# An LSTM over 128 steps on one core: z by column halves, pairs of steps that share banks, and the last two steps' x multiplied directly

## The chip, the cores and the metric

The kernel runs on one core of a Trainium2 chip (trn2). The metric is the device time of one execution in microseconds. Three runs of the kernel before took 665.70, 665.75 and 666.59 us, median 665.75. The engines are TensorE (PE; PEld is its weight load), VectorE (DVE), ScalarE (ACT), GpSimd (POOL) and SyncE (SP), which starts DMA transfers.

## The reference

x has the shape (batch 32, time 128, 512). An LSTM with 512 hidden units runs over the 128 steps, and its h is added to x:

```python
xz = jnp.einsum('ntd,dk->ntk', x, Wx) + b
def step(carry, xz_t):
    prev_h, prev_c = carry
    z = xz_t + prev_h @ Wh                # Wx, Wh: 512 x 2048
    ai, af, ao, ag = jnp.split(z, 4, axis=1)
    i, f, o, g = sigmoid(ai), sigmoid(af), sigmoid(ao), tanh(ag)
    next_c = f * prev_c + i * g
    next_h = o * jnp.tanh(next_c)
    return ((next_h, next_c), next_h)
return x + hs
```

c starts at zero and h at a given h0. Everything is float32.

## The kernel before, in words

**Layout.** z of one step is 128 partitions by 512 columns of float32, one bank of PSUM. The four groups of 32 partitions (j = 0 to 3) hold the 32 batch rows for four slices of 128 hidden units; the 512 columns are the four gates i, f, o, g of 128 units each. A product over 512 inputs goes in four pieces (kc), and each piece is four matmuls of 32 stationary columns, one per j, which stand on different columns of the array. Six tensors z[0] to z[5] are used in turn, one per step, and a seventh, spare, only for products of zeros at the start.

**Precision.** A float32 product is made from fp16 halves: each operand is scaled and cut into hi and lo, and hi x hi, lo x hi and hi x lo are added. Steps 0 to 5 (N32) multiply h in fp32, steps 0 to 7 (NX32) x in fp32.

**h_part** (line 267) is the recurrent product of a step from step 6 on. It waits for the first half of hT_hi, makes 16 matmuls of 512 columns, waits for the second half, makes 16, waits for hT_lo and makes the last 16. Only the last one raises z_done.

**x of a step** is independent of h, and TensorE does it between the h products, several steps ahead. Up to step 25 (TS = 26) x is multiplied directly, 12 pieces per step (x_part); the list X_DUE says how many pieces are done after each step, 10 or 11 in steps 6 to 21. From step 26 on two steps form a pair (a block of 2 x 2), and their x takes seven block products instead of eight (a Strassen-Winograd form): block_product (line 282) is 24 matmuls of 256 columns. even_block and odd_block spread them over two steps, 84 matmuls behind each. Between the block products ScalarE copies and VectorE adds partial results (after_even, after_odd), ScalarE seeds z (seed, seed_pair), and both engines cut x and its sums into fp16 halves (xa_hi_direct, xa_hi_sums, x_sums, xa_rest). Behind step 124 only 60 matmuls are left, behind step 125 24, behind steps 126 and 127 none.

**gates** (line 428, ScalarE) waits for z_done and makes, for the first 64 units and then for the second 64, one activation for i and f together (L432, 2 x 64 columns) and one for g (L433), then o in one piece (L435) and its scaling (L439). It ends with tanh of the transposed c by halves (L443).

**cell** (line 693, VectorE) works by the same halves k = 0, 1, in the order forget(0), let_in(0), forget(1), add(0), let_in(1), turn(0), add(1), turn_o(0), turn(1). L698 is c x f, L703 is i x g, L709 their sum, L714 and L731 transpose c and o. scaled_h (L761 to L767) then makes hT_hi by halves, hT and hT_lo; plain_h does this in fp32 for steps 0 to 4 and the last; output (L744) adds x; SP stores two steps at a time.

**Early extra work.** Behind the gates of steps 0 to 22 ScalarE also makes magnitudes of x (x_mean, L526), fp16 halves of the weights (wh_half, L502; t_half, L515), halves of x (x_half, L490) and seeds (L446), and VectorE their counterparts.

**Loops.** ScalarE's and VectorE's code is written out for steps 0 to 29 and 120 to 127 and is a loop over six steps in between; SP's stores are a loop too. TensorE's code is written out for all steps. Each engine runs its own list in order; semaphores are all that orders them among each other.

Of the kernel before, what the change touches and what calls it, by code (L numbers as in the profile page):

```python
# [5 lines left out]
def lstm_residual_kernel(nc: bass.Bass, x0: bass.AP, xT: bass.AP, h0T: bass.AP, wx: bass.AP, wh: bass.AP,  # L6
                         bias: bass.AP, out: bass.AP):

# [23 lines left out]
    HS = G // 4  # L32
    C = 2
    U = 6
    YS = 6
    H2 = G // 2
    TS = 26
    Q0 = TS // C
    LOOP0 = 5
    LOOP1 = 20  # L40
# [21 lines left out]
    OPEN = 16  # L62
    ZC = 192
# [8 lines left out]
    with ExitStack() as ctx:  # L72
# [10 lines left out]
        x_hi = sb("x_hi", [P, U * XC], fp16)  # L83
        x_lo = sb("x_lo", [P, U * XC], fp16)
# [5 lines left out]
        ifo = sb("ifo", [P, 3 * HS])  # L90
# [16 lines left out]
        z = [ctx.enter_context(nc.psum_tensor(f"z{i}", [P, G], fp32)) for i in range(U)]  # L107
        spare = ctx.enter_context(nc.psum_tensor("spare", [P, G], fp32))
# [42 lines left out]
        if_ready = sem("if_ready")  # L151
        g_ready = sem("g_ready")
        o_ready = sem("o_ready")
# [46 lines left out]

        def split_count(t):

            return 1 + t // C - NX32 // C

# [3 lines left out]
        def _(sp):  # L208
# [5 lines left out]
            def store(it, u):  # L214

                sp.wait_ge(y_ready, it * U + u + C)
                sp.dma_start(out[:, bass.ds(it * U + u, C), :],
                             y[:, u:u + C, :]).then_inc(stored[u // C], 16)
# [11 lines left out]
            with sp.Fori(1, T // U + 1) as it:  # L230
                for u in range(0, U, C):
                    store(it - 1, u)
            for u in range(0, T % U, C):
                store(T // U, u)
            for i in range(YS // C):
                sp.wait_ge(stored[i], 16 * (T // U + (1 if i * C < T % U else 0)))

        @block.tensor
        def _(pe):
            def product_kc(u, stationary, moving, cols, kc, last):  # L240
                for j in range(NS):
                    mm = pe.matmul(z[u][j * B:(j + 1) * B, :], stationary[:, cols + kc * B:cols + (kc + 1) * B],  # L242
                                   moving[:, kc * W + j * G:kc * W + (j + 1) * G], start=False,
                                   stop=last and kc == KC - 1, skip_group_check=True)
                return mm

            def product(u, stationary, moving, cols, last):
                for kc in range(KC):
                    mm = product_kc(u, stationary, moving, cols, kc, last)
                return mm  # L250

            def x32_kc(t, u, kc):
                first = (kc * NF + t) * B if t < NF else t * XC + kc * B
                for j in range(NS):
                    mm = pe.matmul(z[u][j * B:(j + 1) * B, :], x_all[:, first:first + B],  # L255
                                   w32[0][:, kc * W + j * G:kc * W + (j + 1) * G], start=False, stop=False,
                                   skip_group_check=True)
                return mm

            def x_part(t, u, first=0, count=XU):  # L260
                if first == 0:
                    pe.wait_ge(seeded, t + 1)
                    pe.wait_ge(xs_lo, split_count(t))
                for i in range(first, first + count):
                    if i < KC:
                        product_kc(u, x_hi, w_hi[0], u * XC, i, False)
                    elif i < 2 * KC:
                        product_kc(u, x_lo, w_hi[0], u * XC, i - KC, False)
                    else:
                        product_kc(u, x_hi, w_lo[0], u * XC, i - 2 * KC, False)  # L270

            def h_part(t, u, k):

                for half in range(2):

                    pe.wait_ge(hi_ready, 2 * (t - N32) + half + 1)
                    if half == 0 and k is not None:
                        pe.wait_ge(c22_added, k)
                    for w in (w_hi[1], w_lo[1]):
                        for kc in (2 * half, 2 * half + 1):  # L280
                            product_kc(u, hT_hi, w, 0, kc, False)
                pe.wait_ge(lo_ready, t - N32 + 1)
                product(u, hT_lo, w_hi[1], 0, True).then_inc(z_done, 1)

            def block_product(u, part, first, b_hi, b_lo, begin=0, end=6):


                for n in range(begin, end):
                    a, b = ((xa_hi, b_hi), (xa_hi, b_lo), (xa_lo, b_hi))[n // 2]
                    i = n % 2  # L290
                    for j in range(NS):
                        mm = pe.matmul(z[u][j * B:(j + 1) * B, part * H2:(part + 1) * H2],  # L292
                                       a[:, first + i * B:first + (i + 1) * B], b(i, j), start=False, stop=True,
                                       skip_group_check=True)
                return mm
# [14 lines left out]
            def even_block(k, u, begin=True, go_on=True):  # L310

                n, o = (u // C + 2) % 3, (u // C + 1) % 3
                if begin:
                    pe.wait_ge(o_seeded, k + 1)
                    pe.wait_ge(xa_lo_ready, 2 * k + 2)
                    block_product(2 * n + 1, 1, n * SW, *b11).then_inc(p1_done, 1)
                if go_on:
                    block_product(2 * o, 0, o * SW + XB, *b21, begin=3)
                    pe.wait_ge(v_added, 2 * k)
                    block_product(2 * o + 1, 0, o * SW + 3 * XB, *t4)  # L320
                    block_product(2 * o + 1, 1, o * SW + 4 * XB, *t1).then_inc(p5_done, 1)

            def odd_block(k, u, begin=True, go_on=True):

                n, o = (u // C + 2) % 3, (u // C + 1) % 3
                if begin:
                    pe.wait_ge(c11_copied, k + 1)
                    block_product(2 * n + 1, 1, n * SW + 5 * XB, *t2)
                    block_product(2 * n + 1, 0, n * SW + 6 * XB, *t3).then_inc(p7_done, 1)
                    block_product(2 * n, 0, n * SW + XB, *b21, end=3)  # L330
                if go_on:
                    pe.wait_ge(c12_copied, k)
                    block_product(2 * o, 1, o * SW + 7 * XB, *b22).then_inc(p3_done, 1)

            pe.wait_ge(zeros_set, 1)
            for i in range(U):
                for j in range(NS):
                    mm = pe.matmul(z[i][j * B:(j + 1) * B, :], zeros[:, 0:B], zeros[:, 0:G], start=True, stop=True)
                mm.then_inc(opened, 1)

            for k in range(OPEN):
                for j in range(NS):
                    pe.matmul(spare[j * B:(j + 1) * B, 0:ZC], zeros[:, 0:B], zeros[:, 0:ZC], start=True, stop=True)


            pe.wait_ge(x_first[0], 16)
            for part in range(2):
                pe.wait_ge((wx_first, w_loaded[0][0])[part], 16)
                for t in range(AHEAD):
                    if part == 0:  # L350
                        pe.wait_ge(seeded, t + 1)
                    for j in range(NS):
                        first = j * G + part * H2
                        pe.matmul(z[t][j * B:(j + 1) * B, part * H2:(part + 1) * H2], x_all[:, t * B:(t + 1) * B],
                                  w32[0][:, first:first + H2], start=False, stop=False, skip_group_check=True)
            pe.wait_ge(x_first[1], 16)
            for kc in range(1, KC):
                pe.wait_ge(w_loaded[0][kc], 16)
                for t in range(AHEAD):
                    x32_kc(t, t, kc)  # L360

            pe.wait_ge(seeded, AHEAD + 1)
            x32_kc(AHEAD, AHEAD, 0)
# [3 lines left out]
            for t in range(LOOP0 * U):  # L367
                if t == 0:
                    for kc in range(KC):
                        pe.wait_ge(w_loaded[1][kc], 16)  # L370
                        mm = product_kc(0, hT, w32[1], 0, kc, True)
                    mm.then_inc(z_done, 1)
                elif t < N32:
                    for kc in range(KC):
                        if kc % 2 == 0:
                            pe.wait_ge(hT_half if kc == 0 else hT_ready, t)
                        mm = product_kc(t % U, hT, w32[1], 0, kc, True)
                    mm.then_inc(z_done, 1)
                else:
                    if t == N32:  # L380
                        pe.wait_ge(w_hi_ready[1], NP)
# [601 lines left out]
```

## Time and profile before

| what | value |
|---|---|
| median of the runs | 665.75 us |
| the profiled execution's own time | 665.78 us |
| its span, from the first to the last instruction | 664.0 us |
| TensorE busy | 652.4 us, 98% of the span |
| VectorE busy | 537.4 us, 81% |
| ScalarE busy | 420.4 us, 63% |
| granted TensorE clock, mean | 0.998 of full speed |
| DMA | 27.65 MB, nearly all in the first tenth of the span |

Busy time is the share in which an engine has at least one instruction under way. Ends of matmuls are modelled and overlap the next ones, so distances between starts are the better measure of TensorE. In views in order of time, one row may stand for several instructions of one kind (x48).

### The profile page before, as it was taken

What the parts mean: (1) busy time and instruction counts of PE and PEld (TensorE: products, weight loads), DVE (VectorE), ACT (ScalarE), POOL (GpSimd) and SP (SyncE); (2) the same over time, 40 slices, a digit from 0 to 9 for tenths busy, and PEclk for the clock granted to TensorE, in tenths of its full rate; (3) what the DMA queues carried; (4) which work ended last, traced back from release to release, by engine and by line L of the source; (5) the groups of instructions that cost most, each with busy time, mean ns of one, the idle gap of its engine ahead of it and who ended that gap; (6) DMA issues with size and microseconds to landing.
All of it is one profiled execution on the core that took longest, in us unless ns stands there. A gap on an engine that the chain in (4) does not pass through costs nothing.

```text
span 664.0 us, 38403 instructions
## 1 busy us (share of the span) xinstructions
PE 652.4 (98%) x15864; PEld 427.2 (64%) x15864; DVE 537.4 (81%) x2450; ACT 420.4 (63%) x1472; POOL 4.5 (1%) x8
## 2 busy tenths in 40 slices
PE   8999999999999999999999999999999999999994
PEld 4335444446767677677776767767777676776762
DVE  4988888898888878888788887888878888788774
ACT  2678887756656656566665665656666566565652
POOL 0010000000000000000000000000000000000000
PEclk9999999999999999999999999999999999999999
DMA  9970000000000000000000000000000000000000
GB/s 348 413 282 18 10 19 18 10 19 19 12 20 20 11 20 19 19 11 20 19 12 20 19 11 20 20 18 12 19 20 11 20 19 12 19 20 18 13 19 17
DMA packets 14298, 27.65 MB, mean 42 GB/s; under 512 B 1488, under 2 KB 11088, under 8 KB 13264
## 3 DMA queue, kind: packets, MB, share of 16 engines
q1 hardware_dynamic: 13104, 24.45, 9.9%
q8 instruction: 124, 2.03, 1.3%
q10 hardware_dynamic: 1056, 1.05, 0.5%
q14 instruction: 14, 0.11, 0.1%
HBM read 17.10 MB, written 8.39 MB: 38 GB/s over the span
## 4 chain that ended last, share of the span: by engine, by line
PE 96%; DVE 1%; DMA 1%; issue 0%; ACT 0%; SPq 0%; ACTq 0%; DVEq 0%
PE z L242 58%; PE z L292 35%; PE z L255 4%; DMA wx<-in_wx 1%; DVE c L709 0%; DVE c L698 0%; DVE ig L703 0%; ACT ifo L432 0%; DVE hT_hi L761 0%; DVE oT L731 0%; DVE cT L714 0%; DVE hT L752 0%; SPq L221 0%; SPq L222 0%; SPq L220 0%
## 5 line engine op out<-in xcount | busy, mean ns | idle before, releaser
L432 ACT ACTIVATE ifo<-z 128x128 f32<-128x128 f32 x256 | 71.9, 281 | 186.6 <-PE z L242 186.5
L242 PE MATMUL z<-wh_hi,hT_hi 128*32 128x512 f16 x1952 | 147.9, 379 | 4.7 <-DVE hT_hi L761 4.5
L292 PE MATMUL z<-wh,wx 128*32 128x256 f16 x4896 | 151.3, 273 | 0.0
L242 PE MATMUL z<-wh_lo,hT_hi 128*32 128x512 f16 x1952 | 147.7, 379 | 0.0
L292 PEld LDWEIGHTS z<-wh,wx 128*32 128x32 f16 x4896 | 131.0, 97 | 13.5
L242 PE MATMUL z<-wh_hi,hT_lo 128*32 128x512 f16 x1952 | 126.5, 379 | 0.0
L698 DVE TENSOR_TENSOR c<-ifo,c 128x64 f32<-128x64 f32 x256 | 57.7, 225 | 83.8 <-ACT ifo L432 83.4
L292 PE MATMUL z<-wx_hi,wx 128*32 128x256 f16 x2448 | 113.4, 273 | 0.0
L443 ACT ACTIVATE tanhcT<-cT 128x64 f32<-128x64 f32 x256 | 65.7, 257 | 34.4 <-DVE cT L714 29.7
L242 PEld LDWEIGHTS z<-wh_lo,hT_hi 128*32 128x32 f16 x1952 | 52.4, 97 | 52.9
L242 PEld LDWEIGHTS z<-wh_hi,hT_lo 128*32 128x32 f16 x1952 | 52.4, 97 | 52.9
L242 PEld LDWEIGHTS z<-wh_hi,hT_hi 128*32 128x32 f16 x1952 | 46.6, 96 | 43.4 <-DVE hT_hi L761 11.6
L292 PEld LDWEIGHTS z<-wx_hi,wx 128*32 128x32 f16 x2448 | 65.5, 97 | 12.5
L292 PE MATMUL z<-wx_lo,wx 128*32 128x256 f16 x1224 | 68.8, 273 | 0.0
L761 DVE TENSOR_TENSOR hT_hi<-tanhcT,oT 128x64 f16<-128x64 f32 x244 | 55.0, 225 | 14.5 <-DVE oT L731 3.3
L731 DVE STREAM_TRANSPOSE oT<-ifo 128x64 f32<-128x64 f32 x256 | 60.8, 237 | 0.2 <-issue 0.2
L433 ACT ACTIVATE g<-z 128x64 f32<-128x64 f32 x256 | 59.4, 232 | 0.0
L709 DVE TENSOR_TENSOR c<-c,ig 128x64 f32<-128x64 f32 x256 | 57.7, 225 | 0.7 <-DVE c L698 0.3
L714 DVE STREAM_TRANSPOSE cT<-c 128x64 f32<-128x64 f32 x256 | 56.2, 220 | 0.0
L703 DVE TENSOR_TENSOR ig<-ifo,g 128x64 f32<-128x64 f32 x256 | 55.8, 218 | 0.0
L439 ACT ACTIVATE ifo<-ifo,scl 128x128 f32<-128x128 f32 x122 | 49.1, 402 | 4.0
L744 DVE SCALAR_TENSOR_TENSOR y<-hT,scl,x_all 128x128 f32<-128x128 f32 x121 | 41.8, 346 | 0.0
(83 smaller groups left out, 768.4 us busy)
## 6 DMA issues: line engine op xcount, KB each, us to landing
out_y<-y SPq DMA_DIRECT2D x64, 128.0 KB, 1.7
x_all<-in_xT SPq DMA_DIRECT2D x15, 512.0 KB, 16.0
wh<-in_wh SPq DMA_DIRECT2D x4, 1024.0 KB, 17.7
wx<-in_wx SPq DMA_DIRECT2D x3, 1024.0 KB, 11.3
wx<-in_wx ACTq DMA_DIRECT2D x2, 512.0 KB, 6.1
x_all<-in_x SPq DMA_DIRECT2D x1, 288.0 KB, 6.3
bias_raw<-in_bias SPq DMA_DIRECT2D x1, 256.0 KB, 3.2
x_all<-in_xT SPq DMA_DIRECT2D x1, 128.0 KB, 20.7
```

Source lines behind the costliest of these rows:

```text
L242: mm = pe.matmul(z[u][j * B:(j + 1) * B, :], stationary[:, cols + kc * B:cols + (kc + 1) * B], moving[:, kc * W + j * G:kc * W + (j + 1) * ...
L292: mm = pe.matmul(z[u][j * B:(j + 1) * B, part * H2:(part + 1) * H2], a[:, first + i * B:first + (i + 1) * B], b(i, j), start=False, stop=True,
L432: nc.scalar.activation(ifo_if[:, :, s], z_if[:, :, s], ACT.Sigmoid, scale=unscale).then_inc(if_ready, 1)
L433: nc.scalar.activation(g[:, s], z[u][:, 3 * HS + s.start:3 * HS + s.stop], ACT.Tanh, scale=unscale).then_inc(g_ready, 1)
L439: nc.scalar.activation(ifo[:, 2 * HS:3 * HS], ifo[:, 2 * HS:3 * HS], ACT.Copy, scale=scale).then_inc(os_ready, 1)
L443: nc.scalar.activation(tanhcT[:, s], cT[:, s], ACT.Tanh).then_inc(tanhc_ready, 1)
L698: nc.vector.tensor_tensor(c[:, s], ifo[:, HS + s.start:HS + s.stop], c[:, s], ALU.mult).then_inc(fc_ready, 1)
L703: nc.vector.tensor_tensor(ig[:, halves[k]], ifo[:, halves[k]], g[:, halves[k]], ALU.mult).then_inc(ig_ready, 1)
L709: nc.vector.tensor_tensor(c[:, halves[k]], c[:, halves[k]], ig[:, halves[k]], ALU.add).then_inc(c_ready, 1)
L714: nc.vector.transpose(cT[:, halves[k]], c[:, halves[k]]).then_inc(cT_ready, 1)
L731: nc.vector.transpose(oT[:, halves[k]], ifo[:, 2 * HS + halves[k].start:2 * HS + halves[k].stop]).then_inc(oT_ready, 1)
L761: nc.vector.tensor_tensor(hT_hi[:, s], tanhcT[:, s], oT[:, s], ALU.mult).then_inc(hi_ready, 1)
```

## The change

The change keeps the arithmetic, except for the last pair of steps (126, 127), whose x is now multiplied directly.

**Columns by halves.** The host orders the columns of the weights and the bias by halves: the first 256 columns of a step hold i, f, o, g of the first 64 units, the last 256 those of the second. A matmul of h_part, x_part or the fp32 products now has 256 columns (part k of two) instead of 512. h_part makes the first 32 matmuls for both parts, then 32 for part 0 alone, which raise z_done, then 32 for part 1, which raise it again.

**Banks.** There are four tensors z of two banks each. A pair of steps shares one: bank k holds part k of both. The last step has one of its own. Seeds are set for both steps of a pair behind the odd step (up to step 17), eight steps ahead.

**Gates and cell by halves.** One activation makes i, f and o of a half (192 columns), then g; o of half 0 is scaled at once, o of half 1 behind the first tanh. VectorE does f x c, i x g, the sum, the transpose (and o's transpose) for half 0 and then for half 1.

**x behind the steps.** even_block takes b21 whole: 96 matmuls behind an even step, 72 behind an odd one. The direct x of steps 126 and 127 is 24 pieces of 8 matmuls, of which 6, 13, 20 and 24 are done behind steps 123, 124, 125 and 126.

**Other edits.** The loops of ScalarE, VectorE and SP are written out for all 128 steps. Waits on scales_ready and o_ready ahead of each step's gates are dropped where they repeat. Both steps' rescale comes in step 4, x_mean is spread otherwise (one behind odd steps, two behind even ones, in steps 5 to 13), and wh_half in steps 1 and 2 is 2 and 2 pieces instead of 1 and 3. The products of zeros at the start go to z[3].

```diff
+    TE = T - C
+    Q0, QE = TS // C, TE // C
+    X_LAST = {TE - 3: 6, TE - 2: 13, TE - 1: 20, TE: 2 * XU}
...
+        z = [ctx.enter_context(nc.psum_tensor(f"z{i}", [P, 2 * G], fp32)) for i in range(ZS)]
...
+        def z_of(t):
+            return z[(t // C + t // (T - 1)) % ZS]
+        def z_quarter(t, k, j):
+            first = k * G + t % C * H2
+            return z_of(t)[j * B:(j + 1) * B, first:first + H2]
...
+            def product_kc(t, stationary, moving, cols, kc, parts=(0, 1)):
+                for k in parts:
+                    for j in range(NS):
+                        first = kc * W + j * G + k * H2
+                        mm = pe.matmul(z_quarter(t, k, j), stationary[:, cols + kc * B:cols + (kc + 1) * B],
+                                       moving[:, first:first + H2], start=False, stop=True, skip_group_check=True)
...
+            def h_part(t):
+                pe.wait_ge(hi_ready, 2 * (t - N32) + 1)
+                for w in (w_hi[1], w_lo[1]):
+                    for kc in range(KC // 2):
+                        product_kc(t, hT_hi, w, 0, kc)
+                pe.wait_ge(hi_ready, 2 * (t - N32) + 2)
+                for k in range(2):
                     for w in (w_hi[1], w_lo[1]):
+                        for kc in range(KC // 2, KC):
+                            product_kc(t, hT_hi, w, 0, kc, (k,))
+                    if k == 0:
+                        pe.wait_ge(lo_ready, t - N32 + 1)
+                    for kc in range(KC):
+                        mm = product_kc(t, hT_lo, w_hi[1], 0, kc, (k,))
+                    mm.then_inc(z_done, 1)
...
+            def even_block(m):
+                q = m + 2
+                if Q0 <= q < QE:
+                    pe.wait_ge(o_seeded, q - Q0 + 1)
+                    pe.wait_ge(xa_lo_ready, 2 * (q - Q0 + 1))
+                    block_product(C * q + 1, 1, q % XS2 * SW, *b11).then_inc(p1_done, 1)
+                q = m + 1
+                if Q0 <= q < QE:
+                    first = q % XS2 * SW
+                    pe.wait_ge(v_added, 2 * (q - Q0 + 1))
+                    block_product(C * q, 0, first + XB, *b21)
+                    block_product(C * q + 1, 0, first + 3 * XB, *t4)
+                    block_product(C * q + 1, 1, first + 4 * XB, *t1).then_inc(p5_done, 1)
...
+                if t in X_LAST:
+                    while done < X_LAST[t]:
+                        x_part(TE + done // XU, done % XU)
                         done += 1
...
+            def gates(t, unscale, scale):
+                for k in range(2):
+                    act.wait_ge(z_done, 2 * t + k + 1)
+                    zk = z_part(t, k)
+                    nc.scalar.activation(ifo[:, k, :], zk[:, 0:3 * HH], ACT.Sigmoid, scale=unscale).then_inc(ifo_ready, 1)
+                    nc.scalar.activation(g[:, halves[k]], zk[:, 3 * HH:4 * HH], ACT.Tanh,
                                          scale=unscale).then_inc(g_ready, 1)
+                    if scale is not None and k == 0:
+                        scaled_o(t, k, scale)
                 for k, s in enumerate(halves):
                     act.wait_ge(cT_ready, 2 * t + k + 1)
                     nc.scalar.activation(tanhcT[:, s], cT[:, s], ACT.Tanh).then_inc(tanhc_ready, 1)
+                    if scale is not None and k == 0:
+                        scaled_o(t, 1, scale)
...
+                if t == 2 or t > 2 and t % C == 1:
+                    first = NX32 if t == 2 else t - 1 + ZS * C
+                    r = 0 if first < NA else 1
+                    if first < TS:
+                        act.wait_ge(scales_ready, r + 1)
+                        for i in range(C):
+                            seed(first + i, s_both[r])
...
+                    first = NXA + 3 * (t - 5) // 2
+                    for n in range(first, first + 2 - t % 2):
                         x_mean(n)
...
+            def cell(t, o_is_ready, o_count):
+                for k, s in enumerate(halves):
+                    dve.wait_ge(ifo_ready, 2 * t + k + 1)
+                    nc.vector.tensor_tensor(c[:, s], ifo[:, k, HH:2 * HH], c[:, s], ALU.mult).then_inc(fc_ready, 1)
                     dve.wait_ge(g_ready, 2 * t + k + 1)
+                    nc.vector.tensor_tensor(ig[:, s], ifo[:, k, 0:HH], g[:, s], ALU.mult).then_inc(ig_ready, 1)
                     dve.wait_ge(fc_ready, 2 * t + k + 1)
                     dve.wait_ge(ig_ready, 2 * t + k + 1)
+                    nc.vector.tensor_tensor(c[:, s], c[:, s], ig[:, s], ALU.add).then_inc(c_ready, 1)
                     dve.wait_ge(c_ready, 2 * t + k + 1)
+                    nc.vector.transpose(cT[:, s], c[:, s]).then_inc(cT_ready, 1)
+                    if k == 0:
+                        dve.wait_ge(o_is_ready, o_count - 1)
+                        turn_o(0)
```

## Rows read from the trace of the kernel before

**Rows 1.** The page, busy us (share of the span) xinstructions, by engine.

```profile
PE 652.4 (98%) x15864; PEld 427.2 (64%) x15864; DVE 537.4 (81%) x2450; ACT 420.4 (63%) x1472; POOL 4.5 (1%) x8
```

**Rows 2.** The page, shares of the chain that ended last, by engine.

```profile
PE 96%; DVE 1%; DMA 1%; issue 0%; ACT 0%; SPq 0%; ACTq 0%; DVEq 0%
```

**Rows 3.** The list of waits: who waited for whom, us, times, longest.

```profile
PE z L242 <- DVE hT_hi L761: 4.5, 4, 2.5
```

**Rows 4.** The chain from 400 to 420 us: start us, us, what.

```profile
401.89 2.59 PE z L242 x48
404.48 2.29 PE z L292 x84
...
416.54 2.59 PE z L242 x48
```

**Rows 5.** Timeline of one step, 404 to 407 us: start us, us, instruction.

```profile
404.31 1.48 PE L292 MATMUL z<-wh,wx 128*32 128x256 f16 x48
404.53 0.28 ACT L432 ACTIVATE ifo<-z 128x128 f32<-128x128 f32 x1 [1.81 <-PE z L242]
404.84 0.23 DVE L698 TENSOR_TENSOR c<-ifo,c 128x64 f32<-128x64 f32 x1 [0.74 <-ACT ifo L432]
404.98 0.22 DVE L703 TENSOR_TENSOR ig<-ifo,g 128x64 f32<-128x64 f32 x1
...
405.92 0.24 DVE L731 STREAM_TRANSPOSE oT<-ifo 128x64 f32<-128x64 f32 x1
406.08 0.20 DVE L714 STREAM_TRANSPOSE cT<-c 128x64 f32<-128x64 f32 x1
406.25 0.22 DVE L761 TENSOR_TENSOR hT_hi<-tanhcT,oT 128x64 f16<-128x64 f32 x1
```

**Rows 6.** Timeline of VectorE in written-out steps, 184 and 641 us.

```profile
184.13 0.22 DVE L805 TENSOR_TENSOR wx<-wx,x_all 128x64 f32<-128x64 f32 x1
184.38 0.23 DVE L807 TENSOR_TENSOR wx<-x_all,wx 128x64 f32<-128x64 f32 x1
...
641.56 0.28 DVE L764 TENSOR_TENSOR hT<-tanhcT,oT 128x128 f32<-128x128 f32 x1
641.95 0.29 DVE L767 TENSOR_TENSOR hT_lo<-hT,hT_hi 128x128 f16<-128x128 f32 x1
```

**Rows 7.** Timeline of the last three steps, 645 to 662 us.

```profile
645.81 0.22 DVE L761 TENSOR_TENSOR hT_hi<-tanhcT,oT 128x64 f16<-128x64 f32 x1
...
646.09 0.61 PE L242 MATMUL z<-wh_hi,hT_hi 128*32 128x512 f16 x8 [0.42 <-DVE hT_hi L761]
...
648.92 0.28 ACT L432 ACTIVATE ifo<-z 128x128 f32<-128x128 f32 x1 [2.52 <-PE z L242]
...
650.92 0.62 PE L242 MATMUL z<-wh_hi,hT_hi 128*32 128x512 f16 x8 [1.40 <-DVE hT_hi L761]
...
653.81 0.28 ACT L432 ACTIVATE ifo<-z 128x128 f32<-128x128 f32 x1 [2.87 <-PE z L242]
...
656.19 0.61 PE L242 MATMUL z<-wh_hi,hT_hi 128*32 128x512 f16 x8 [2.50 <-DVE hT_hi L761]
...
661.30 0.23 DVE L752 TENSOR_TENSOR hT<-tanhcT,oT 128x64 f32<-128x64 f32 x1
```

**Rows 8.** Timeline of ScalarE: gates of steps 8 and 24, extra work of step 11.

```profile
76.25 0.28 ACT L432 ACTIVATE ifo<-z 128x128 f32<-128x128 f32 x1
...
93.08 0.68 ACT L446 ACTIVATE z<-bias_raw,scl 128x512 f32<-128x512 f32 x1
93.69 1.04 ACT L526 ACTIVATE x_abs<-x_all 128x1024 f16<-128x1024 f32 x1
...
94.73 1.14 ACT L515 ACTIVATE wh<-wx,scl 128x1024 f16<-128x1024 f32 x1
...
155.49 0.28 ACT L432 ACTIVATE ifo<-z 128x128 f32<-128x128 f32 x1 [1.27 <-PE z L242]
```

**Rows 9.** The chain from 621 to 627 us, where the loops end.

```profile
625.44 0.42 issue
```

More of the change, by code:

```diff
@@ L229, in _ @@
                 load_x(n)
[L230 to L234, printed above, removed]
+            for t in range(0, T, C):
+                store(t)
             for i in range(YS // C):
-                sp.wait_ge(stored[i], 16 * (T // U + (1 if i * C < T % U else 0)))
+                sp.wait_ge(stored[i], 16 * (T // YS + (1 if i * C < T % YS else 0)))
@@ L252, in x32_kc @@
[L252 to L262, printed above, removed]
-                    pe.wait_ge(xs_lo, split_count(t))
[L264 to L278, printed above, removed]
-                    for w in (w_hi[1], w_lo[1]):
[L280 to L283, printed above, removed]
@@ new lines, in x32_kc @@
+            def x32_kc(t, kc, parts=(0, 1)):
+                for k in parts:
+                    for j in range(NS):
+                        first = kc * W + j * G + k * H2
+                        stationary = (x_by_kc[:, kc, t, :] if t < NF else
+                                      x_all[:, t * XC + kc * B:t * XC + (kc + 1) * B])
+                        mm = pe.matmul(z_quarter(t, k, j), stationary, w32[0][:, first:first + H2], start=False,
+                                       stop=True, skip_group_check=True)
+                return mm
@@ L295, in block_product @@
+            def block_product(t, part, first, b_hi, b_lo):
+                for a, b in ((xa_hi, b_hi), (xa_hi, b_lo), (xa_lo, b_hi)):
+                    for i in range(2):
+                        for j in range(NS):
+                            mm = pe.matmul(z_quarter(t, part, j), a[:, first + i * B:first + (i + 1) * B], b(i, j),
+                                           start=False, stop=True, skip_group_check=True)
                 return mm
@@ new lines, in open_bank @@
+            def open_bank(i, k):
+                for j in range(NS):
+                    mm = pe.matmul(z[i][j * B:(j + 1) * B, k * G:(k + 1) * G], zeros[:, 0:B], zeros[:, 0:G], start=True,
+                                   stop=True)
+                return mm
+            pe.wait_ge(zeros_set, 1)
+            for i in range(ZS):
+                if i == ZS - 1:
+                    for k in range(OPEN):
+                        open_bank(i, k % 2)
+                for k in range(2):
+                    mm = open_bank(i, k)
@@ L349, in _ @@
                 for t in range(AHEAD):
[L350 to L355, printed above, removed]
+                    if part == 0 and t % C == 0:
+                        pe.wait_ge(seeded, t + C)
+                    x32_kc(t, 0, (part,))
             pe.wait_ge(x_first[1], 16)
@@ L529, in _ @@
             act.wait_ge(bias_loaded, 16)
-            for i in range(U):
-                act.wait_ge(opened, i + 1)
-                seed(i, 1.0)
+            for t in range(NX32):
+                if t % C == 0:
+                    act.wait_ge(opened, t // C + 1)
+                seed(t, 1.0)
             for kc in range(KC - 1):
@@ L540, in _ @@
             unscale_reg = act.alloc_register("unscale_reg")
-            for t in range(LOOP0 * U):
+            for t in range(T):
                 if t == N32:
@@ L620, in _ @@
[L620 to L634 removed]
+                    if Q0 <= m + 4 < QE:
+                        xa_hi_direct(m + 4)
@@ L737, in output @@
+                    if k == 0:
+                        dve.wait_ge(o_is_ready, o_count - 1)
+                        turn_o(0)
+            def turn_o(k):
+                nc.vector.transpose(oT[:, halves[k]], ifo[:, k, 2 * HH:3 * HH]).then_inc(oT_ready, 1)
+            def output(t, unscale):
+                u = t % YS
+                if u % C == 0 and t >= YS:
+                    dve.wait_ge(stored[u // C], 16 * (t // YS))
                 dve.wait_ge(hT_ready, t + 1)
-                if isinstance(t, int) and t < NF:
+                if t < NF:
```

504 lines of the change are left out of this document (189 added, 315 removed).

## The prediction

> **What bounds the kernel now.** I read the page's busy time first: TensorE is busy 98% of the span of 664.0 us [rows 1], and the chain that ended last is 96% TensorE [rows 2]. Its list of waits shows that only four waits for the new h cost TensorE time, 4.5 us together [rows 3]. The chain in the middle of the run shows why: a step is 48 matmuls of 512 columns for h in 2.59 us and then 84 of 256 columns for x in 2.29 us, and the period is (416.54 - 401.89) / 3 = 4.883 us [rows 4]. Four matmuls, one per 32 output partitions, run side by side, so I count in groups of four: G = 2.59 / 12 = 0.2158 us for 512 columns, g = (4.883 - 2.59) / 21 = 0.1092 us for 256.
>
> Below that lies a second loop, from the end of h's products through the gates on ScalarE, the cell on VectorE and hT_hi back to TensorE. Where TensorE waits for it, the period is 650.92 - 646.09 = 4.83 us [rows 7]: 0.05 below the work. Both limits have to be counted.
>
> The profiled execution took 665.78 us, 1.78 more than its span; the median of the runs shown is 665.75. I sum against 665.78.
>
> **What the split costs TensorE.** Two g for one G is 0.2184 - 0.2158 = 0.0025 us more. 122 steps have 12 groups of h, and 18 steps have 12 groups of x done directly: 1680 groups, +4.2 us. The 51 groups in fp32 of the first steps are halved too; no row shows that pair side by side, so between nothing and 4 x 0.0025 each; I take +0.3. The last pair of x costs 42 g by blocks and 48 g directly: +0.7. Everything else has the same columns, so TensorE's work grows by 5.2 us. A gain can only come out of idle time.
>
> The Trainium skill ("TensorE: Matmul & The Clock Gate", Back-to-back issue gap) gives each matmul N/2.4 plus about 2.5 ns, which is the excess that rows 4 show. The same section names about 131 ns for N = 512 and 81 ns for N = 128 where each matmul has its own weight load; by that, halving would cost some 65 ns a group and over 100 us in all. The 84 pairs of load and matmul in 2.29 us [rows 4] are 27 ns each, so the trace disagrees.
>
> **Idle time that goes.** Ahead of the last three steps TensorE waits 0.42, 1.40 and 2.50 us [rows 7]: 4.3, because no x is left to multiply. At step 120, where the loops end, VectorE pauses 0.42 us [rows 9], some 0.32 of it on TensorE. From step 8 to step 24 the gates' starts lie 79.24 us apart [rows 8]; the work is 16 x 2.59 + 159 G + 21 g = 78.05, so 1.2 us are waits; the two steps before add some 0.3 and steps 24 to 29 0.1. The end behind the last step is worth 0.3 (below). Sum: 6.6.
>
> **The new loop.** z's first half is done after 16 of 24 groups: 1.75 us into h's products. From there:
> - to ScalarE 0.22 (404.31 to 404.53) and to VectorE 0.31 more [rows 5]; with 192 columns instead of 128 in the first activation I add 0.05: 2.33.
> - VectorE then runs c, ig, add, transpose for one half at a time, where it now alternates halves. Independent instructions start 0.14 apart, behind a transpose 0.16 to 0.17 [rows 5]. A dependent one starts 0.03 after the end of its source with one wait (184.13 to 184.38), 0.11 after it with two (641.56 to 641.95) [rows 6]. So ig to add 0.33, add to transpose 0.26. From c to hT_hi: 0.14 + 0.33 + 0.26 + 0.16 + 0.16 + 0.14 + 0.33 + 0.26 + 0.18 = 1.97 (before: 406.25 - 404.84 = 1.41 [rows 5]).
> - hT_hi to TensorE 0.28 (645.81 to 646.09) [rows 7].
> Sum 4.58 us, against 4.83. The second half's gates come at 2.62 + 0.22 + 0.36 = 3.20, while VectorE reaches them at 3.38: they don't bind. It is VectorE's order, and no longer z's end, that sets the loop.
>
> TensorE's work between two starts of h is now uneven: x gives 24 groups behind even steps, 18 behind odd ones: 48 g = 5.24 and 42 g = 4.586 us. The odd one lies 0.01 above the loop. A shorter loop gains nothing there, as the work stays; a longer one costs up to 0.07 us (a second wait: 653.81 - 650.92 = 2.89 against 648.92 - 646.09 = 2.83 in rows 7) on each of 48 odd steps. So 0 to 3.4 us; I take 0.5, near the margin that the sum gives. VectorE's other work fits: behind an odd step it ends about 0.2 us late for the next first half, but that even step has 0.66 to spare.
>
> **The tail.** Behind steps 122 and 123 there are 18 groups (step 123: six of blocks, twelve of x), then 14, 14 and 8. So work is 4.586, 4.586, 4.15, 4.15, 3.49 and the last three are set by the loop: idle 0.43 + 0.43 + 1.09 = 1.9 us come in for the 4.3. After the last step hT ends the cell at 4.79 us behind h's start, where it was 661.30 - 656.19 = 5.11: the 0.3 above.
>
> **ScalarE early on.** It also makes seeds, magnitudes of x and halves of weights in steps 5 to 21. A seed is 0.61, a magnitude 1.04, a half of weights 1.07 to 1.14 from start to next start [rows 8]. Seeds now come two at a time behind odd steps. Steps 11 and 13 get two seeds, a magnitude and a half of weights: free at 4.34 + 0.16 + 1.22 + 1.04 + 1.07 = 7.83 us after h's start, while the next first half is ready at 5.02 + 1.97 = 6.99: 0.84 late, and the loop grows by that to 5.4 against 5.02 of work. Step 12 follows late with two magnitudes and a split of x (I put the split at 0.4, an estimate between a third and all of a seed) and step 13 starts from there: stalls 0.40 + 0.47 + 0.86 = 1.7 us, and 0.1 for steps 6 to 10. Nothing to 3; I take 1.8.
>
> **No loops.** ScalarE's and VectorE's code for steps 30 to 119 is now straight. Pauses without a releaser, like the one that makes step 126 last 656.19 - 650.92 = 5.27 instead of 4.83 [rows 7], I expect some 15 times in the 90 steps, about 0.2 us each, a quarter of it exposed: +0.7 (bounds 0 and 3). SP's stores stay where they were.
>
> **Sum.** 4.2 + 0.3 + 0.7 - 6.6 + 1.9 + 0.5 + 1.8 + 0.7 = +3.5 us: 665.78 + 3.5 = 669.3, 669.2 beside the median.
>
> **Rivals.**
> - *No new waits (same).* ScalarE's lateness, odd steps and pauses cost nothing: +3.5 - 3.0 = +0.5, 666.2. For: each is my own timing, with 0.01 us of margin in the odd step. Against: rows 8 leave ScalarE little room even now.
> - *The cell is longer (slower).* A second wait somewhere in the loop adds 0.07: the odd steps cost 3.4 instead of 0.5 and the tail 0.2 more: 672.3. For: rows 6 show that waits in pairs cost this.
> - *The step is set by the loop already (faster).* TensorE's even pace would hide waits, and with a loop of 4.58 the step falls to its bare columns, 45 groups of 256 at 2.4 GHz = 4.80: over 90 steps -7.5 instead of +2.8, so 659.0. For: 4.83 and 4.883 are close. Against: 2.59 and 2.29 repeat in unlike places [rows 4]. It decides once the mean step is below 4.83.
> - *Issue-bound (much slower).* 360 instead of 264 instructions of TensorE in a step; if their supply holds it back, even 0.1 us a step gives 680. The 84 matmuls in 2.29 us already run at that rate [rows 4], in bursts. The pace by weight loads that I weighed above would be of this kind, and has its share of the 0.03.
> By the Trainium skill ("Runtime: Kernel Launch", Instruction fetch mechanics) instructions stream in 16 KiB blocks and sequential fetch is mostly hidden; no row here shows a block's boundary.
>
> **Numbers.** This kernel's measurement can tell 0.2%, 1.3 us. Forecast 0.50, longer cell 0.17, issue-bound 0.03: slower 0.70. No new waits 0.22: same. Loop-set 0.08: faster. The time is the forecast's, 669.2. Its own range is 667.3 to 671; with the first two rivals' ends 665.9 to 672.8.
>
> **What would show it.** Chain: 96 matmuls of h in 2.62 us; 72 and 96 of x in 1.97 and 2.62; a mean step of 4.91 to 4.93. Waits of TensorE for hT_hi: three in the tail of 0.4, 0.4 and 1.1, several near steps 12 to 15, few or short ones behind odd steps. c to hT_hi 1.97. I am wrong if the middle steps average under 4.89, if odd steps wait over 0.05 us each, or if steps 12 to 15 pass without a wait.

## The result and the profile after

The changed kernel takes 706.71 us (median of 4 runs, 704.97 to 707.83), the kernel before 665.89 on the same chip (4 runs, 665.70 to 666.59): a ratio of 1.0609 [1.0581, 1.0636], slower by 40.8 us. The forecast was 669.2. The profiled execution took 707.67 us with a span of 705.9; the granted clock is 1.0, so the clock has no part in it.

The page of the changed kernel: span, busy time by engine, the queue that brings instructions, and the shares of the chain that ended last.

```profile
span 705.9 us, 50885 instructions
PE 677.7 (96%) x22976; PEld 616.9 (87%) x22976; DVE 559.5 (79%) x2442; ACT 433.8 (61%) x1462; POOL 4.7 (1%) x8
q8 instruction: 180, 2.95, 1.7%
PE 84%; DVE 6%; issue 4%; ACT 3%; DMA 2%; SPq 0%; POOL 0%; DVEq 0%; ACTq 0%
```

Against [rows 1] TensorE has 7112 matmuls more and as many weight loads. Against [rows 2] its share of the chain falls from 96% to 84%, and "issue" (time in which an engine waits for nothing that the profile shows) rises from 0 to 4%. The line of q8 is the new clue: 180 packets in 2.95 MB are 16 KB each, and TensorE's 2 x 22976 instructions in blocks of 256 are 179.5. So q8 brings TensorE's instructions, 256 to a packet, which is 128 matmuls with their 128 weight loads. (Before, 2 x 15864 / 256 = 123.9, and its page has 124 such packets.)

The list of waits of the changed kernel (who waited for whom, us, times, longest):

```profile
PE z L262 <- issue: 10.0, 31, 0.4
PE z L329 <- issue: 6.8, 20, 0.9
PE z L262 <- DVE hT_hi L752: 1.4, 2, 0.8
```

The wait that the change attacks did shrink, from 4.5 us [rows 3] to 1.4. In its place stand 51 pauses without a releaser. Where they lie is seen in the chain, from 404 to 424 us:

```profile
404.37 0.28 issue
404.66 1.38 PE z L262 x43
406.04 1.97 PE z L329 x72
408.00 0.33 PE z L262 x13
408.33 0.07 issue
408.40 2.47 PE z L262 x83
410.88 1.21 PE z L329 x45
412.08 0.06 issue
412.14 1.60 PE z L329 x51
413.74 2.08 PE z L262 x77
415.81 0.34 issue
```

Count the matmuls between two pauses: 43 + 72 + 13 = 128, 83 + 45 = 128, 51 + 77 = 128. Pauses lie 128 matmuls apart or a multiple of that, in h's part or in x's, wherever the count falls. In [rows 4] there is none. The pauses cost more than they show: the profile ends a 256-column matmul 273 ns after its start, while the next one of its group's place starts 109 ns after it, so some 0.17 us of each pause lie beneath modelled ends. By the matmuls' starts there are 75 pauses between 200 and 600 us, at 75 of the some 107 block boundaries there, with 25.9 us over the regular spacing. Visible idle time there is 400 - 386.74 = 13.3 us, and 75 x 0.17 more make 26. The mean step of 30 to 119 is 5.286 us, where it was 4.883.

### The profile page after: what moved, and what is told of

It is laid out like the page before. It is cut to its first block, busy times and chain, and to the rows that moved or that the text cites. A ratio compares the mean times of both kernels' runs of the same rounds, so it can differ in the third digit from the quotient of the medians.

```text
span 705.9 us, 50885 instructions
## 1 busy us (share of the span) xinstructions
PE 677.7 (96%) x22976; PEld 616.9 (87%) x22976; DVE 559.5 (79%) x2442; ACT 433.8 (61%) x1462; POOL 4.7 (1%) x8
## 3 DMA queue, kind: packets, MB, share of 16 engines
q8 instruction: 180, 2.95, 1.7%
q10 hardware_dynamic: 1056, 1.05, 0.4%
## 4 chain that ended last, share of the span: by engine, by line
PE 84%; DVE 6%; issue 4%; ACT 3%; DMA 2%; SPq 0%; POOL 0%; DVEq 0%; ACTq 0%
PE z L262 51%; PE z L329 34%; DMA wx<-in_wx 2%; DVE wx_lo L676 1%; ACT x_abs L558 1%; DVE wh_lo L676 1%; DVE c L710 1%; DVE cT L712 1%; DVE wx_hi L851 1%; ACT z L476 1%; DVE c L705 1%; DVE ig L707 0%; DVE wx_magn L844 0%; ACT wh L547 0%; DVE oT L718 0%
## 5 line engine op out<-in xcount | busy, mean ns | idle before, releaser
L262 PE MATMUL z<-wh_hi,hT_hi 128*32 128x256 f16 x3904 | 196.9, 273 | 4.2 <-issue 2.3
L262 PE MATMUL z<-wh_lo,hT_hi 128*32 128x256 f16 x3904 | 194.0, 273 | 4.3 <-issue 3.6
L262 PE MATMUL z<-wh_hi,hT_lo 128*32 128x256 f16 x3904 | 168.3, 273 | 3.7 <-issue 3.3
L459 ACT ACTIVATE ifo<-z 128x192 f32<-128x192 f32 x256 | 84.1, 329 | 133.1 <-PE z L262 132.7
L262 PEld LDWEIGHTS z<-wh_lo,hT_hi 128*32 128x32 f16 x3904 | 127.4, 97 | 10.9 <-issue 10.0
L262 PEld LDWEIGHTS z<-wh_hi,hT_hi 128*32 128x32 f16 x3904 | 125.8, 97 | 11.2 <-issue 7.6
L262 PEld LDWEIGHTS z<-wh_hi,hT_lo 128*32 128x32 f16 x3904 | 119.7, 97 | 9.4 <-issue 7.9
L329 PEld LDWEIGHTS z<-wx_hi,wx 128*32 128x32 f16 x2400 | 80.7, 97 | 5.0 <-issue 4.3
L473 ACT ACTIVATE ifo<-ifo,scl 128x64 f32<-128x64 f32 x244 | 83.2, 341 | 0.0
L759 DVE TENSOR_TENSOR hT_lo<-hT,hT_hi 128x128 f16<-128x128 f32 x122 | 35.7, 292 | 13.4 <-DVE hT L756 0.9
```

The source lines that it names most:

```text
L262: mm = pe.matmul(z_quarter(t, k, j), stationary[:, cols + kc * B:cols + (kc + 1) * B], moving[:, first:first + H2], start=False, stop=True ...
L329: mm = pe.matmul(z_quarter(t, part, j), a[:, first + i * B:first + (i + 1) * B], b(i, j), start=False, stop=True, skip_group_check=True)
L459: nc.scalar.activation(ifo[:, k, :], zk[:, 0:3 * HH], ACT.Sigmoid, scale=unscale).then_inc(ifo_ready, 1)
L473: nc.scalar.activation(o, o, ACT.Copy, scale=scale).then_inc(os_ready, 1)
```

## The experiments

Ratios are to the kernel before, run in turn on the same chip; its median was 667.27, 667.18 and 667.14 us in the three groups of runs below. Theory A: the supply of TensorE's instructions is the bound, a block of 256 taking about 3.6 to 3.75 us on the mean, while its 128 matmuls of 256 columns need 32 x 0.1092 = 3.49. The letters of its rivals stand in the expectations.

**Only the split.** The kernel before, with its loops and its order, h's fp16 products halved in columns within the same bank.

```diff
+def halved_kc(u, stationary, moving, cols, kc):
+    for k in range(2):
+        for j in range(NS):
+            first = kc * W + j * G + k * H2
+            mm = pe.matmul(z[u][j * B:(j + 1) * B, k * H2:(k + 1) * H2], ...,
+                           moving[:, first:first + H2], ...)
 ...
-    product_kc(u, hT_hi, w, 0, kc, False)
+    halved_kc(u, hT_hi, w, 0, kc)
 ...
-product(u, hT_lo, w_hi[1], 0, True).then_inc(z_done, 1)
+for kc in range(KC):
+    mm = halved_kc(u, hT_lo, w_hi[1], 0, kc)
+mm.then_inc(z_done, 1)
```

> The kernel before with one edit: every fp16 product of h (steps 6 to 127) is made of two matmuls of 256 columns in place of one of 512, in the same bank, with z_done raised once at the end and the loops as they are. The result is unchanged. Theory A (supply of TensorE's instructions): the changed kernel pauses every 128 matmuls, that is 256 instructions or 16 KB, because the next block's fetch takes about 3.7 us and 128 matmuls of 256 columns only 3.49. A step here has 180 matmuls as in the changed kernel, so 1.41 blocks of at least 3.7 us: about 5.2 us a step instead of 4.88, 665.8 + 122 x 0.3 = 695 to 705 us, with pauses put down to issue every 128 matmuls. Theory B (only the fixed cost of more matmuls): 665.8 + 1464 x 0.0025 = 669.5 us. Theory C (banks: the changed kernel goes to another bank every four matmuls and lets two steps share banks): 669.5 us here too, since the banks stay as before.

Measured: 704.86 us (700.23 to 705.54), ratio 1.0574 [1.0555, 1.0593]. The split alone is slower by 37.6 us, though it changes no wait, no bank and no other engine. Its chain has the same pauses (this execution took 700.23, the lowest of its five):

```profile
333.94 0.59 issue
334.52 0.62 PE z L303 x16
335.14 2.62 PE z L251 x96
337.76 0.43 PE z L303 x15
338.20 0.17 issue
```

16 + 96 + 15 = 127, a block but for one matmul. Banks (C) and a fixed cost per matmul (B), both at 669.5, are out.

**Only the loops.** The kernel before with the loops of ScalarE, VectorE and SyncE written out.

```diff
-with act.Fori(LOOP0, LOOP1) as it:
+for it in range(LOOP0, LOOP1):
```

> The kernel before with the loops of ScalarE, VectorE and SyncE written out and nothing else changed. The result is unchanged. Theory A: TensorE's instructions are as before, and those of the other engines are few; 665 to 668 us, with VectorE's pauses of 0.1 to 0.4 us as the only cost. Theory D (the loss comes from the other engines' instructions, now fetched all along, which crowd TensorE's fetches or delay the cell): 690 us or more.

Measured: 665.42 us (ratio 0.9969 [0.9948, 0.9989]). TensorE stays fully busy from 200 to 600 us, and the pause of [rows 9] is gone. A like one of VectorE, 0.3 us, stands in step 124 instead (its gates start at 643.65, the next ones 5.20 us later, where the two steps behind take 4.90). Straight code on the other engines costs nothing that the median shows; how much of the gain is its own is taken up below. D is out.

**The change with whole columns.** The changed kernel, with each pair of h's 256-column matmuls as one of 512 into one bank. All waits, both raises of z_done a step and the other engines' code are kept. Products land in the other step's columns, so this kernel leaves the LSTM's recurrence out; only its time counts.

```diff
 for kc in range(KC // 2):
-    product_kc(t, hT_hi, w, 0, kc)
+    wide_kc(t, hT_hi, w, kc, kc)
 ...
-for kc in range(KC):
-    mm = product_kc(t, hT_lo, w_hi[1], 0, kc, (k,))
+for kc in (2 * k, 2 * k + 1):
+    mm = wide_kc(t, hT_lo, w_hi[1], kc, k)
```

> The changed kernel with one edit: each pair of its 256-column matmuls of h (fp16) is one of 512 columns that goes whole into one bank, so h has 48 matmuls and 2.59 us again, with both raises of z_done, the order of banks, gates, cell and tail as in the changed kernel. The values of z are not those of the LSTM: products land in the other step's columns of the bank, so this kernel leaves the recurrence out and serves for its time alone. Theory A: a step has 132 matmuls, a block of 256 instructions lasts 4.7 us on average, the pauses go. What is left is my sum without the split of h: 669.2 - 3.7 = 665.5 us, within 663 to 668. Theories C and D (banks, or the other engines' straight code): the pauses stay and it takes 695 us or more.

Measured: 666.14 us (665.93 to 666.83), ratio 0.9991 [0.9981, 1.0]. The chain of this kernel has no pause:

```profile
301.26 1.97 PE z L335 x72
303.23 2.59 PE z L309 x48
305.82 2.62 PE z L335 x96
```

So of the changed kernel's time, 706.71 - 666.14 = 40.6 us are due to halving h's matmuls (medians of two chips; by the ratios 1.0609 and 0.9991 it is 41). 122 steps x 12 groups x 0.0025 = 3.7 of it are the fixed cost of the prediction; the other 37 or so are the pauses.

**The supply by itself.** The kernel before with streams of matmuls of zeros on TensorE behind the last step, where every other engine has finished.

```diff
+stream(512, 512)
+stream(1536, 256)
+stream(1536, 128)
+with pe.Fori(0, 24) as _:
+    stream(64, 256)
+with pe.Fori(0, 24) as _:
+    stream(64, 128)
+with pe.Fori(0, 4) as _:
+    stream(720, 256)
+with pe.Fori(0, 3) as _:
+    stream(1440, 256)
```

> The kernel before with streams of matmuls for the zeros' bank behind its last step, on TensorE alone: 512 matmuls of 512 columns, 1536 of 256 and 1536 of 128, all written out; then loops of 24 x 64 matmuls of 256 and of 128 columns, 4 x 720 of 256 and 3 x 1440 of 256. The result is unchanged. Theory A: written out, 128 matmuls take 6.9 us at 512 columns (work), about 3.7 us at 256 (work is 3.49) and again about 3.7 at 128 columns (work about 1.8), with one pause each 128 matmuls; in the short loops the pauses go and four matmuls take 0.109 and 0.056 us. Whether loops of 1440 and 2880 instructions run without pauses is open; it tells how much TensorE holds. Theory E (a limit of the issue of weight loads and matmuls, whatever their source): the same pace written out and in a loop, and no period of 128.

Measured: 1053.12 us, one run. Its chain, from the end of the last step on:

```profile
660.90 53.16 PE spare L421 x1446
714.06 0.08 issue
...
725.10 3.68 PE spare L421 x128
728.78 0.07 issue
...
736.61 1.97 PE spare L421 x128
738.58 1.77 issue
740.36 1.97 PE spare L421 x128
742.33 1.50 issue
...
776.01 157.04 PE spare L421 x6377
...
940.54 19.83 PE spare L421 x719
960.37 2.97 issue
963.34 39.08 PE spare L421 x1361
1002.43 0.07 issue
```

- The first row holds the 512 matmuls of 512 columns (at 6.91 us for 128) and 934 of 256: seven blocks run at 3.49 before the first pause, and then most take 3.68 + 0.07 = 3.75. The packets of q8 show why it takes seven. With 512 columns they start 6.9 us apart (662.13, 668.99, 675.84), one for each block used, so no stock builds up. Counted back from the pauses, each brings the block that is wanted next, and has landed over 5 us ahead of its use. With 256 columns that margin is 2.4 us at first (packet of 689.52) and 1.4 six blocks later (packet of 711.26). TensorE takes up a block no sooner than 1.2 to 1.6 us after its packet has ended, so there the pauses begin.
- With 128 columns TensorE is done with a block in 1.97 us and waits 1.50 to 1.77 for the next. From 736.61 to 772.42 there are ten blocks: 3.58 us each. Half the columns bring next to nothing: the bound is not in the columns.
- The two short loops and the first larger one (1440 instructions, four passes) lie in the row of 157.04 us. By the matmuls' starts, the short loops take 3.493 us for 128 matmuls of 256 columns and 2.036 for 128 of 128, without a pause. The same instructions at the same or a closer spacing, but fetched once: E, a limit of issue whatever the source, is out.
- The loop of 2880 instructions pauses at each return (2.97) and again later. It was fetched anew in each pass: from 922 us to the end q8 brings 37 packets (the view of DMA for 922 to 1051 us), where one pass is 2880 / 256 = 11.25.

```profile
q8 instruction: 37, 0.61, 2.0%
```

The loop of 1440 instructions brings six packets in its first pass (842 to 862 us) and none in the three that follow (862 to 922 us). So TensorE keeps at least 1440 instructions and fewer than 2880, for use again; it does not follow that it fetches as many ahead. The Trainium skill ("Runtime: NRT & Kernel Launch", Instruction fetch mechanics) says 2048 for what TensorE holds; the run agrees.

**The threshold.** Two kernels in between: only hT_lo's products halved (148 matmuls a step), and hT_lo's with the second half of hT_hi's (164). The edits are shown against the kernel of "Only the split".

```diff
-    halved_kc(u, hT_hi, w, 0, kc)
+    product_kc(u, hT_hi, w, 0, kc, False)
```
```diff
+    if half == 1:
         halved_kc(u, hT_hi, w, 0, kc)
+    else:
+        product_kc(u, hT_hi, w, 0, kc, False)
```

> The kernel before with only the last third of each fp16 product of h (hT_lo) made of halves: a step has 148 matmuls. The result is unchanged. Theory A (a block of 256 instructions is not supplied faster than one in about 3.7 us): 128 matmuls take 4.23 us on average and at least 3.82 (116 halves in a row and 12 wide ones), so no pause at all, only the fixed cost: 665.8 + 122 x 4 x 0.0025 = 667.0 us. Theory G (each added matmul costs its share of the loss, in proportion): a third of the 39 us of the full split, 679 us.

> The same with the last two thirds of h's products as halves (second half of hT_hi, and hT_lo): 164 matmuls a step. The result is unchanged. Theory A: 148 halves stand in a row, so a block can be used up in 3.49 us, but on average 128 matmuls take 3.82 us, just above the supply; few and short pauses: 665.8 + 2.4 + 1 to 8 = 669 to 676 us. Theory G: two thirds of 39, 692 us.

Measured: 668.61 us (ratio 1.0024 [1.0014, 1.0035]) and 671.11 (1.0062 [1.0027, 1.0097]). In the second, 164 matmuls follow each other without a pause, 148 of them with 256 columns:

```profile
302.24 1.75 PE z L251 x64
303.98 2.29 PE z L306 x84
306.28 0.86 PE z L242 x16
```

Its step needs 128 matmuls every 128 x 4.89 / 164 = 3.81 us, and by the matmuls' starts there are two pauses between 200 and 600 us, of about 0.15 us each. At 180 a step the need is 3.49, and the changed kernel got them every 128 x 5.286 / 180 = 3.76 us on the mean. The cost is a step and not a slope: 1.4 and 3.9 us for a third and two thirds of the split, 37.6 for the whole. G, a price on each added matmul, is out.

**Fewer waits.** The kernel without loops, with ScalarE's repeated waits for the scales and for o dropped; then both again, side by side.

```diff
-if t + 1 >= N32:
+if t + 1 in (N32, NA):
     act.wait_ge(scales_ready, 1 if t + 1 < NA else 2)
 ...
-act.wait_ge(o_ready, t + 1)
```

> The kernel before with the loops of ScalarE, VectorE and SyncE written out and with ScalarE's repeated waits dropped: scales_ready only in steps 5 and 23, o_ready behind the gates nowhere. The result is unchanged. Where the gates' first activation now has one wait instead of two, z's end reaches it in 0.43 instead of 0.50 us, so the loop is 4.83 instead of 4.90 us in steps 6 to 29 and in the last two. If that second wait is what makes it, TensorE's waits for hT_hi in the steps with 10 pieces of x shrink by 0.07 us each (8 to 10 of them), steps 24 to 29 lose 0.02 each and the tail 0.14: 1.0 us less than without loops, 664.4 us. If the wait costs nothing, the time is that of the kernel without loops, 665.4 us.

> The kernel before without the loops of ScalarE, VectorE and SyncE, once more, with five rounds and beside the one with fewer waits on the same chip. The pause at the loops' end and the one in step 126 were some 0.7 us together in the trace of before; if they are what the loops cost, this kernel is 0.5 to 1 us faster than before, 0.1 to 0.2%. If the 0.3% measured first was the chip's own spread, the ratio's interval now holds 1.

> The kernel before without those loops and with the repeated waits dropped, beside the one above. If the second wait ahead of the gates costs 0.07 us where the loop sets the step, this one is 0.5 to 1 us faster than the one above; if not, they are equal within 0.3 us.

Measured: 665.71 us (0.9991 [0.9976, 1.0006]) for the first; then 665.50 without loops (0.9985 [0.9972, 0.9998]) and 665.32 with fewer waits too (0.9982 [0.9968, 0.9996]). The medians are equal within 0.2 us, and by them the dropped waits are worth nothing. The traces say otherwise. The gates of step 30 start at (timeline of ScalarE, first with the waits, then without):

```profile
184.74 0.28 ACT L432 ACTIVATE ifo<-z 128x128 f32<-128x128 f32 x1 [1.24 <-PE z L242]
183.93 0.28 ACT L432 ACTIVATE ifo<-z 128x128 f32<-128x128 f32 x1 [1.29 <-PE z L242]
```

That is 0.81 us earlier, and each of the last two steps takes 4.83 us instead of 4.90. Where the loop through gates and cell sets the step, the second wait costs 0.07 us.

What hides it is the granted clock, which differs between executions of one kernel. Of the kernel before, 24 of the 66 executions here had a mean clock of 0.998 or more, with medians of 665.85, 665.99 and 665.91 us by group; the others had 667.39, 667.29 and 667.53. The profiled execution of the first run shows such a case near the end: TensorE had waited 2.05 us for hT_hi and gone on at 655.01, and from 655.20 on it was granted half its clock (1.2 GHz) for 3.4 us. The view by windows (length, then busy us of TensorE, its weight loads, VectorE, ScalarE, GpSimd; granted clock; DMA share; GB/s):

```profile
655.20:658.60 3.40, 3.40 (x36) 1.37 (x32) 0.98 (x4) 0.00 (x0) 0.00 (x0) 0.50 0.00 0
```

Its last step takes 6.51 us from gates to gates instead of 4.83. At a mean clock of 0.998 or more, the kernel without loops takes 665.45 us (median of 9 of its 12 executions) and the one with fewer waits too 664.53 (6 of 12): the dropped waits are worth 0.9 us, within the 0.5 to 1 expected. Likewise, writing the loops out gains 0.4 to 0.5 us (665.42 against 665.85, 665.45 against 665.91), under 0.1%; the rest of the 0.15 to 0.3% goes with the clock. Why fewer executions had the lower clock in these kernels is not shown. The changed kernel (0.999 and 1.0) and the one with whole columns (0.998 to 1.0) had none of it.

## Why the prediction was wrong

**The step that failed** is the dismissal of the rival "Issue-bound (much slower)", which got 0.03. The mechanism stood there with its count (360 instructions in a step instead of 264), and it named the size on which all hangs, the delay a step: the mean step came out at 5.286 us where I expected 4.91 to 4.93, so 0.37 us on some 100 steps are the 37 us that are missing from 669. It was set aside with "the 84 matmuls in 2.29 us already run at that rate, in bursts". That row [rows 4] shows what TensorE can do with instructions that it has. It says nothing of how fast more arrive: 84 matmuls with their loads are 168 instructions, less than a block of 256, and from 60 us on no 128 matmuls in a row of the kernel before take less than 4.67 us (these 84 and 44 of h). The rate that mattered was the mean over many blocks: before 128 x 4.883 / 132 = 4.73 us a block, after 3.49 wanted, and no row lay between. For other terms without a row the prediction put bounds on both sides (nothing to 4 x 0.0025 for the fp32 groups, 0 and 3 for the pauses); for this one I put none, and the range ended at 672.8.

The prediction's sentence from the Trainium skill (the same section: sequential fetch is mostly hidden) holds for the kernel before and in the two partial splits, and fails from 128 matmuls in 3.49 us on. The other page weighed there ("TensorE: Matmul & The Clock Gate", Back-to-back issue gap: about 81 ns for N = 128 with own weight loads) would, by the prediction's estimate from it, have given over 100 us for another reason: the pace of weight loads. The short loop ran such pairs, four side by side, at 2.036 us for 128, 16 ns each, so that its figure doesn't bind here stands.

**The other terms**, read from the kernel with whole columns, which has everything but the split. I expected 665.5 for it and it took 666.14, so their sum was off by 0.6 us; singly they were off by more.

*Split, +4.2.* Right as a fixed cost: 96 matmuls of h in 2.62 us. The third of the split gives (668.61 - 667.18) = 1.4 us, where 488 groups x 0.0025 = 1.2.

*The loop and the tail.* In the kernel with whole columns, h's parts of the last steps start at 648.60, 653.03 and 657.47 (timeline of TensorE):

```profile
648.60 0.62 PE L309 MATMUL z<-wh_hi,hT_hi 128*32 128x512 f16 x8
...
653.03 0.61 PE L309 MATMUL z<-wh_hi,hT_hi 128*32 128x512 f16 x8
...
657.47 0.62 PE L309 MATMUL z<-wh_hi,hT_hi 128*32 128x512 f16 x8 [0.79 <-DVE hT_hi L758]
```

and VectorE's first half of the cell runs from c to hT_hi in 657.23 - 655.36 = 1.87 us (timeline of VectorE):

```profile
655.36 0.23 DVE L711 TENSOR_TENSOR c<-ifo,c 128x64 f32<-128x64 f32 x1 [1.03 <-ACT ifo L465]
...
657.23 0.18 DVE L758 TENSOR_TENSOR hT_hi<-tanhcT,oT 128x64 f16<-128x64 f32 x1
```

The loop is 4.43 us, where I summed 4.58: the cell takes 1.87 instead of 1.97, and the way from z to the gates has one wait less, 0.07 us by the traces above, while I had taken it from the kernel before, with both. So the new loop is indeed shorter than the old one of 4.83 [rows 7], and the waits of the last steps are about 0.3 + 0.3 + 0.96 = 1.5 us instead of 1.9 (0.96 is the 0.79 shown and the 0.17 beneath modelled ends).

*Odd steps, +0.5.* Nothing: with 0.15 us more of margin no odd step waits, and the mean step of 30 to 119 is 4.883 us as before. The view by windows for 200 to 600 us, in that kernel:

```profile
200.00:600.00 400.00, 400.00 (x10820) 289.08 (x10812) 338.35 (x1599) 263.07 (x943) 0.00 (x0) 1.00 0.06 17
```

and in the changed kernel:

```profile
200.00:600.00 400.00, 386.74 (x13660) 363.81 (x13653) 318.80 (x1480) 241.83 (x872) 0.00 (x0) 1.00 0.06 17
```

*ScalarE early on, +1.8.* Place right, size too small. From step 8 to step 24 that kernel takes 158.52 - 76.78 = 81.74 us for 78.1 of work, 3.6 of waits. The gates of steps 11 to 14, and the extra work ahead of the second (timeline of ScalarE):

```profile
91.74 0.31 ACT L465 ACTIVATE ifo<-z 128x192 f32<-128x192 f32 x1
...
96.49 1.13 ACT L553 ACTIVATE wh<-wx,scl 128x1024 f16<-128x1024 f32 x1
97.53 0.31 ACT L465 ACTIVATE ifo<-z 128x192 f32<-128x192 f32 x1
...
102.62 0.31 ACT L465 ACTIVATE ifo<-z 128x192 f32<-128x192 f32 x1
...
108.77 0.31 ACT L465 ACTIVATE ifo<-z 128x192 f32<-128x192 f32 x1
```

Periods of 5.79, 5.09 and 6.15 us behind 5.02 of mean work: 2.0 us lost, about the 1.7 that I put on these three. What I missed is in steps 15 to 23: in seven of them VectorE starts its cell 0.80 to 1.16 us behind ScalarE's gates, where 0.34 is usual, through its own extra work. I had looked at ScalarE alone.

*No loops, +0.7.* Wrong sign. I read the pause of [rows 9] as a thing of straight code; writing the loops out removed it and gained 0.4 to 0.5 us at the same clock. Straight code has such pauses too (0.3 us in step 124), but the mean step of 30 to 119 stays at 4.882 us, so those in the 90 steps cost nothing.

**The rivals.** "No new waits" (666.2 with the split) is out even without the pauses: the early waits are there, and larger. "The cell is longer" is out: the cell is shorter. "The step is set by the loop already" is out: without the pauses the step is 4.883 and not 4.80.

**The gain that was sought.** Even without pauses, the split would leave 666.14 + 3.7 = 669.8 us: what the last steps give back, 4.3 - 1.5 = 2.8 us, goes into the halved matmuls and the early waits.

**Left open.** Why a block takes 3.6 to 3.75 us to arrive. The trace shows its parts. In the changed kernel, from 200 to 600 us, the next packet of q8 starts 1.0 to 2.0 us after TensorE has gone on from a pause (median 1.24), takes 1.05 on the mean, and TensorE goes on 1.2 to 1.6 us after it has ended (median 1.40): 3.7 together. As a packet does not start until about when the block before it is taken up, these parts follow each other and do not overlap. What each of them is made of stays open. Other traffic is not needed: the streams ran after all other work, at the same pace. Loading weights once for both halves of the columns, which would take the added instructions away, was not tried.

## What to carry to other kernels

Ahead of a change that adds instructions to a busy engine, take the mean time between blocks of instructions (here 128 matmuls with their loads), over many steps and not in a burst, and compare it with what the instruction queue has been seen to sustain; where the new rate lies beyond any seen, the range has to reach there. Room to keep instructions is no stock fetched ahead; whether there is one shows in the times of the packets. On TensorE a wide matmul is also cheap supply: half the columns means half the time in which the next block can arrive. Where a pause has no releaser, count instructions between pauses before looking for a wait. And where two kernels differ by less than executions of one do, compare them at the same granted clock, and in their traces.

## What the runs showed of the hardware

- Where TensorE waits for its straight code, 256 instructions arrive in 3.58 (streams of 128 columns) to 3.76 us (the changed kernel) on the mean. At 3.81 us of work a block this costs about 3.9 - 976 x 0.0025 = 1.5 us of 671 (up to 4 by the ratio's interval), at 3.49 it costs 37 us of 707.
- It fetches one block ahead and no more: at 6.91 us a block, the packets of q8 came 6.9 us apart too, and seven blocks at 3.49 used up the margin.
- A loop of 1440 instructions repeats without fetching and without pauses; one of 2880 is fetched in every pass, with a pause of about 3 us at its return.
- Four matmuls side by side in 32-column tiles, each with its own weight load, run at 27 ns each for 256 columns and 16 ns for 128, once their instructions are there.
- Writing out the loops of ScalarE and VectorE did not hurt: with 1472 and 2450 instructions of work in the whole run, the kernel gained 0.4 to 0.5 us.
- A second wait ahead of ScalarE's gates, long met, costs 0.07 us where the step hangs on it (4.90 against 4.83 us).
